# The residual stream of two feed-forward stacks accumulated in PSUM instead of SBUF

## The edit

The two `B` banks become one tensor `BB` whose [feature half, token pair] regions hold the residual itself. The turned normalised x of LN2 and LN4 is written there as matmuls without clearing what other tiles left, and `ffb` adds its products on top (`start=False`) instead of starting anew. `H` is no longer written in the stacks: no whole copies, no update. The parts are read from PSUM with the bias added: high 0 by ScalarE, low 0, high 1 and low 1 by VectorE in this order (`h_parts`). As the bank holds no bias, the second block's parts add the sum of two biases, `b13`. GpSimd no longer takes part in the split. The first parts of a stack are made by feature half (both tiles of a pair at once) instead of by tile, and two products of the adapters move from `B` to `T`.

```diff
...
@@ -187,7 +188,8 @@
         A = [ctx.enter_context(nc.psum_tensor(f"A{i}", [P, S], F32)) for i in range(2)]
         T = ctx.enter_context(nc.psum_tensor("T", [P, KC, S], F32))
-        B = [ctx.enter_context(nc.psum_tensor(f"B{i}", [P, S], F32)) for i in range(2)]
+        BB = ctx.enter_context(nc.psum_tensor("BB", [P, KC, S], F32))
+        B = [BB[:, c] for c in range(KC)]
         XA = ctx.enter_context(nc.psum_tensor("XA", [P, KC, PT], F32))
         XB = ctx.enter_context(nc.psum_tensor("XB", [P, KC, D], F32))
...
@@ -250,10 +252,11 @@
         def norm_bank(r, t):
+            if r in (LN2, LN4):
+
+                return BB[:, :, t * P:(t + 1) * P]
             if r == LN1 and t >= TPP:
                 bank = (flat(XA[:]), flat(XB[:]))[t % TPP]
-            elif r == LN4 or (r == LN2 and t >= TPP):
-                bank = B[t % TPP]
             else:
                 bank = T[:, t % TPP]
             return bank[:, 0:D].rearrange("p (c t) -> p c t", c=KC)
@@ -267,12 +270,20 @@
         def lora_bank(i):
-            return flat3(B[i - 1]) if i in (1, 2) else XB[:]
+            return flat3(T[:, i - 1]) if i in (1, 2) else XB[:]
+
+        def h_bank(j, c):
+
+            return BB[:, c, j * PT:(j + 1) * PT]
         def ffn(use, b):
             return NBLK * use + b
+
+        def h_bias(b, c):
+
+            return col(V_B1, c) if b == 0 else b13[:, c:c + 1]
         def nh(use, b, j):
             return NPAIR * ((NBLK - 1) * use + b) + j
@@ -354,8 +365,7 @@
                     pe.wait_ge(ld["lora"], 16)
                     pe.wait_ge(tr_done, NPAIR)
                 elif i < 3:
-                    for c in range(KC):
-                        pe.wait_ge(x2_done[c], 1)
+                    pe.wait_ge(ti_done, KC * NPAIR)
                 else:
                     pe.wait_ge(wf_done, 1 if i == 3 else i)
                 for c in range(KC):
@@ -365,23 +375,25 @@
             def turn_norm(r, j):
+                into_h = r in (LN2, LN4)
                 for t in tiles(j):
                     pe.wait_ge(ln_norm, NT * r + t + 1)
-                    if r == LN2 and t >= TPP:
-                        pe.wait_ge(wf_done, 3)
-                    elif r != LN1 and t >= TPP:
+                    if into_h and t >= TPP:
+                        pe.wait_ge(n_lo, NT * r + TPP)
+                    elif r == LN3 and t >= TPP:
                         pe.wait_ge(n_lo, NT * r + t - TPP + 1)
-                        if r == LN4:
-                            pe.wait_ge(h_copy[1], t - TPP + 1)
                     elif r == LN2:
-                        pe.wait_ge(ti_done, KC * NPAIR)
+                        for c in range(KC):
+                            pe.wait_ge(x2_done[c], 1)
                     elif r == LN3:
                         pe.wait_ge(g_done, KC * NPAIR * NBLK)
                     elif r == LN4:
                         pe.wait_ge(x_done, NT * 2)
                         pe.wait_ge(lrow_ready, 1)
                     for c in range(KC):
-                        ins = pe.transpose(norm_bank(r, t)[:, c], NRM[:, t, c * P:(c + 1) * P], ident[:])
+
+                        ins = pe.matmul(norm_bank(r, t)[:, c], NRM[:, t, c * P:(c + 1) * P], ident[:], is_transpose=True,
+                                        start=(t == 0 or not into_h), stop=True, skip_group_check=into_h)
                     ins.then_inc(ln_turn, 1)
...
@@ -514,7 +526,7 @@
                         if t == TPP * j:
                             if f % NBLK == 0 and j == 0:
                                 if use == 0:
-                                    pe.wait_ge(h_copy[use], TPP)
+                                    pe.wait_ge(wf_done, 3)
                                 else:
                                     pe.wait_ge(n_lo, NT * (LN3 + 1))
                             else:
@@ -532,27 +544,22 @@
                     pe.wait_ge(wf_hi, 2 * b + 2)
                     pe.wait_ge(wf_lo, 2 * b + 2)
                 slot = W_FF0 + 2 * b + 1
-                n = nh(use, b, j)
-                if b == 0 and j == 0:
-                    pe.wait_ge(h_copy[use], NT)
-                else:
-                    pe.wait_ge(h_done, KC * n)
                 for m in range(KC):
                     for k in range(KC):
                         pe.wait_ge(g_hi, KC * (NPAIR * f + j) + k + 1)
                         for wp in range(2):
-                            pe.matmul(B[m][:, 0:PT], W[:, slot, wp, k, m * P:(m + 1) * P], GH[j][:, k, :],
-                                      start=(k == 0 and wp == 0), stop=False)
+                            pe.matmul(h_bank(j, m), W[:, slot, wp, k, m * P:(m + 1) * P], GH[j][:, k, :],
+                                      start=False, stop=False, skip_group_check=True)
                     for k in range(KC):
                         pe.wait_ge((g_lo0, g_lo1)[k], NPAIR * f + j + 1)
-                        ins = pe.matmul(B[m][:, 0:PT], W[:, slot, 0, k, m * P:(m + 1) * P], GL[j][:, k, :],
-                                        start=False, stop=(k == KC - 1))
+                        ins = pe.matmul(h_bank(j, m), W[:, slot, 0, k, m * P:(m + 1) * P], GL[j][:, k, :],
+                                        start=False, stop=(k == KC - 1), skip_group_check=True)
                     ins.then_inc(b_mm, 1)
             def ffb_tokens_begin(use, j, i):
                 if j == 0:
-                    pe.wait_ge(h_done, KC * NPAIR * (NBLK - 1) * (use + 1))
+                    pe.wait_ge((h_lo0, h_lo1)[i], NPAIR * (NBLK - 1) * (use + 1))
                 elif use == 0:
                     pe.wait_ge(lru_done, 1)
                     pe.wait_ge(wf_done, NLIN)
@@ -727,11 +734,10 @@
                     act.wait_ge(ln_turn, NT * r + t + 1)
                     act.activation(HH[j][:, :, i * P:(i + 1) * P], norm_bank(r, t), ACT.Identity).then_inc(n_hi, 1)
-            def norm_whole(j):
-
-                for i, t in enumerate(tiles(j)):
-                    act.wait_ge(n_lo, NT * LN2 + t + 1)
-                    act.activation(H[j][:, :, i * P:(i + 1) * P], norm_bank(LN2, t), ACT.Identity).then_inc(h_copy[0], 1)
+            def h_start_high(r, j, c):
+
+                act.wait_ge(ln_turn, NT * r + TPP * (j + 1))
+                act.activation(HH[j][:, c], h_bank(j, c), ACT.Identity).then_inc(n_hi, 1)
             def conv_out(j):
@@ -809,8 +815,8 @@
             def h_high(use, b, j):
                 n = nh(use, b, j)
-                act.wait_ge(h_done, KC * n + 1)
-                act.activation(HH[j][:, 0], H[j][:, 0], ACT.Identity).then_inc(h_hi0, 1)
+                act.wait_ge(b_mm, KC * n + 1)
+                act.activation(HH[j][:, 0], h_bank(j, 0), ACT.Identity, bias=h_bias(b, 0)).then_inc(h_hi0, 1)
             def ff_gelu(use, b, j):
                 f = ffn(use, b)
@@ -849,10 +855,11 @@
                 dequant(i)
             ln_squares(LN2, 0)
             weight_high(0)
-            norm_high(LN2, 0)
+            for c in range(KC):
+                h_start_high(LN2, 0, c)
             ln_squares(LN2, 1)
             weight_high(1)
-            norm_whole(0)
+            act.wait_ge(bias_sum, 1)
             for i in BY_POOL[NEARLY:]:
                 dequant(i)
@@ -862,12 +869,10 @@
                         ff_squares(use, b, j)
                         if (use, b, j) == (0, 0, 0):
                             for i in range(TPP):
-                                norm_high(LN2, 1, (i,))
+                                h_start_high(LN2, 1, i)
                                 ff_norms(use, b, j, (i,))
                         else:
                             ff_norms(use, b, j)
-                        if (use, b, j) == (0, 0, 0):
-                            norm_whole(1)
                         if use == 0 and (b, j) == (NBLK - 1, 1):
                             ln_squares(LN3, 0, (0,))
                         if b and j == 0:
...
@@ -1002,16 +1003,7 @@
                 for b in range(NBLK):
                     for j in range(NPAIR):
                         ff_rstds(use, b, j)
-                        if b == NBLK - 1:
-                            if j == 0:
-                                h_low(use, b - 1, 1)
-                            beside(b, j)
-                        else:
-                            beside(b, j)
-                            if b and j == 0:
-                                h_low(use, b - 1, 1)
-                            elif j:
-                                h_low(use, b, 0)
+                        beside(b, j)
                         if not g_low_on_dve(use, b, j):
                             g_low(use, b, j)
@@ -1084,17 +1076,17 @@
                 for i, t in enumerate(tiles(j)):
                     part = (slice(None), slice(None), slice(i * P, (i + 1) * P))
+                    dve.wait_ge(n_hi, NT * r + t + 1)
+                    low(HL[j][part], norm_bank(r, t), HH[j][part], n_lo)
+
+            def h_start_low(r, j):
+
```

(78 more changed lines are left out.)

## The program it belongs to

```python
x = x + rglru_block(norm(x))          # gated linear recurrence: gelu branch * scan of gates, projected
x = x + ffn(norm(x))
x = x + lru(norm(x))                  # linear, folded into one 256 x 256 matrix and a row
x = x + ffn(norm(x))

def ffn(h):
    for blk in range(3):
        y = qlora_linear(h, 2 * blk)      # 4-bit weights with scales, plus rank-32 product, plus bias
        y = layernorm(y, gamma[blk], beta[blk])
        y = gelu(y)
        y = qlora_linear(y, 2 * blk + 1)
        h = y + h                         # the residual stream that the change concerns
    return h
```

## The kernel as it stood

| | before |
|---|---|
| time, median of 3 runs | 124.92 us (124.84 to 125.02) |
| the profiled execution's own time | 124.69 us |
| its span, slowest core | 122.9 us (cores 121.6 to 122.9) |
| mean granted TensorE clock of the cores | 0.970 to 0.986 |
| PE busy | 110.1 us (90%) |
| DVE busy | 101.5 us (83%) |
| ACT busy | 73.2 us (60%) |
| POOL busy | 57.7 us (47%) |
| chain that ended last | PE 38%, DVE 37%, POOL 8%, issue 7%, ACT 6%, DMA 2% |

### Its profile

One profiled execution on the slowest core, in us unless ns is written; L12 is line 12 of the kernel. 1 busy time (PEld: TensorE's weight loads), 2 busy tenths in 40 slices (PEclk: granted clock), 3 DMA queues, 4 the chain that ended last, 5 costly groups with the idle time before them and its releaser, 6 DMA issues.

```text
span 122.9 us, 2227 instructions; the slowest of 8 cores (121.6 to 122.9 us)
## 1 busy us (share of the span) xinstructions
PE 110.1 (90%) x720; PEld 96.1 (78%) x720; DVE 101.5 (83%) x343; ACT 73.2 (60%) x190; POOL 57.7 (47%) x93
## 2 busy tenths in 40 slices
PE   6999962999996799498999999989998999999991
PEld 6999842999875688397778798866785989998890
DVE  1998999657999999999998869985979887788352
ACT  5002860459990149887678969344459878787720
POOL 6324395000213698787497868621336144434300
PEclk9999997569999999999999999999999999999998
DMA  2799999996000000000000000000000000000023
GB/s 48 170 295 311 273 180 404 385 295 243 19 3 0 5 0 3 0 3 0 0 5 0 0 0 0 5 0 0 0 3 0 0 5 0 3 0 0 0 72 103
DMA packets 3824, 8.70 MB, mean 71 GB/s; under 512 B 570, under 2 KB 1092, under 8 KB 3524
## 3 DMA queue, kind: packets, MB, share of 16 engines
q1 hardware_dynamic: 3812, 8.56, 22.8%
HBM read 8.03 MB, written 0.52 MB: 70 GB/s over the span
## 4 chain that ended last, share of the span: by engine, by line
PE 38%; DVE 37%; POOL 8%; issue 7%; ACT 6%; DMA 2%; POOLq 0%; DVEq 0%
PE A L345 6%; PE B L544 5%; PE A L348 4%; POOL rstd L933 4%; PE T L522 4%; DVE GH L1050 3%; DVE HL L1053 3%; DVE GL L1053 3%; PE B L548 3%; PE T L329 2%; PE B L608 2%; DVE NRM L1081 2%; POOL rstd L939 2%; DMA vec<-vectors 2%; PE A L340 2%
## 5 line engine op out<-in xcount | busy, mean ns | idle before, releaser
L345 PE MATMUL A<-W,HH 128*128 128x256 f32 x120 | 19.8, 285 | 1.1 <-DVE HH L1050 1.1
L939 POOL TENSOR_TENSOR rstd<-ss,mhalf 128x1 f32<-128x1 f32 x24 | 13.8, 591 | 11.0 <-ACT SQ L800 10.9
L345 PEld LDWEIGHTS A<-W,HH 128*128 128x128 f32 x120 | 16.4, 189 | 2.0 <-DVE HH L1050 1.4
L933 POOL TENSOR_TENSOR rstd<-ve,mhalf 128x1 f32<-128x1 f32 x16 | 8.8, 575 | 16.9 <-ACT NRM L720 11.2
L348 PE MATMUL A<-W,HL 128*128 128x256 f32 x60 | 14.3, 308 | 0.3 <-POOL HL L928 0.2
L808 ACT ACTIVATE NRM<-A,rstd 128x256 f32<-128x256 f32 x24 | 11.4, 475 | 3.5 <-POOL rstd L939 3.0
L800 ACT ACTIVATE SQ<-A,root_eps 128x256 f32<-128x256 f32 x24 | 11.3, 474 | 3.6 <-PE A L348 3.4
L819 ACT ACTIVATE G<-T,vec,gam 128x256 f32<-128x256 f32 x24 | 12.2, 559 | 2.1 <-PE T L522 1.4
L928 POOL TENSOR_TENSOR HL<-H,HH 128x256 fp32r<-128x256 f32 x10 | 7.8, 778 | 8.6 <-ACT HH L813 5.4
L1400 DVE SCALAR_TENSOR_TENSOR H<-B,vec,H 128x256 f32<-128x256 f32 x16 | 7.5, 481 | 5.1 <-PE B L548 4.9
L720 ACT ACTIVATE NRM<-X,sbias 128x256 f32<-128x256 f32 x12 | 6.0, 504 | 9.1 <-DVE sbias L1063 9.1
(11 more groups left out here) (240 smaller groups left out, 284.9 us busy)
## 6 DMA issues: line engine op xcount, KB each, us to landing
QI<-q SPq DMA_DIRECT2D x6, 256.0 KB, 15.4
WF<-scales SPq DMA_DIRECT2D x6, 256.0 KB, 15.6
BN<-lru_b SPq DMA_DIRECT2D x1, 1024.0 KB, 13.6
CT<-lru_c SPq DMA_DIRECT2D x1, 1024.0 KB, 15.2
X<-x SPq DMA_DIRECT2D x2, 256.0 KB, 5.7
WFOLD<-w_fold SPq DMA_DIRECT2D x1, 512.0 KB, 6.4
WGATE<-w_gates SPq DMA_DIRECT2D x1, 512.0 KB, 8.0
WP<-w_p SPq DMA_DIRECT2D x2, 256.0 KB, 8.4
```

Of the source, the lines that this page charges most:

```text
L345: pe.matmul(out, hi[:, k, i * P:(i + 1) * P], W[:, slot, wp, k, :], start=(first and wp == 0), stop=False)
L933: pool.tensor_tensor(rstd[:, t:t + 1], ve[:, t:t + 1], mhalf[:], ALU.pow).then_inc(ln_rstd, 1)
L939: pool.tensor_tensor(rstd[:, t:t + 1], ss[:, t:t + 1], mhalf[:], ALU.pow).then_inc(ff_rstd, 1)
```

## A guess before measuring

The prediction took TensorE to bound the second stack, with the last low part's lateness passing through. Its terms +0.8, +0.4 and +0 made +1.2 us, less 0.2 us for copies: 125.9 us, between 124.4 and 127.1 us.

## Timing with the edit

Slower: a run takes 0.87% more time than it did.

The changed kernel takes 125.85 us (125.70 to 126.04, 4 runs) against 124.91 us before: ratio 1.0087, 95% interval 1.0069 to 1.0104. The change made the kernel slower, by 0.94 us. In some executions two of the cores run at a mean clock of 0.81 to 0.83 and take 4 to 6 us longer; the ratios and intervals of this document leave such executions out.

A forecast was written before the change was run, and what follows sets the result against it.

The forecast's parts named there:

- TensorE bounds the second stack; the low part's lateness passes through: Second stack: the chain of waits is almost all TensorE; a later last low part costs time, an earlier gains at most 0.3 us a step.
- 0.2 us a step, +0.8 us: Second stack's four steps: VectorE's serial order behind high 0 ends low 1 0.2 us later each step, +0.8 us.
- +0.4 us at the start of the second stack, as two casts stand where one did: Start of stack two: ScalarE has two casts of 0.39 us instead of one before the last norm's squares, +0.4 us.
- The first stack: nothing net: Stack one: removed update and copies give back perhaps 0.5 us, the serial order takes about as much again, +0 us net.
- Less 0.2 us for the copies ahead of casts: Copies that no longer stand before casts: 0.2 us taken off the sum.
- Strongest way to the other side: the first stack gains more, and the low part comes 0.2 us earlier a step, 124.0 us: Lighter VectorE and freed GpSimd gain more in stack one, low part 0.2 us earlier a step: about 124.0 us; faster 0.22.

## Afterwards

### Why the change made the kernel slower, and where the prediction was right and wrong

**Main cause.** VectorE makes low 0, high 1 and low 1 in this order, and low 0 waits for ScalarE's high 0, so the last part of the residual comes 0.36 us later after the start of high 0 than before (1.90 against 1.54 us). Before, half 1 had no tie to high 0: VectorE updated and split it while ScalarE made high 0 and GpSimd low 0. The next product, its squares, reciprocal root and normalisation hang on that part, so the lateness repeats: a step of the second stack takes 4.49 us instead of 4.13 us, four steps +1.5 us. With high 1 made ahead of low 0 and nothing else altered, the step takes 3.98 us and the kernel 122.68 us instead of 125.85 us, 1.65% faster than the kernel before. The change as a whole is thus a gain; the order gave it away. That the parts are read from PSUM is not the cause: high 1 takes the same 0.48 us in the fast order.

In both orders the step is one turn of the same loop, and its pieces add up to it (us, one step of the second stack on the slowest core):

| | low 0, high 1, low 1 | high 1, low 0, low 1 |
|---|---|---|
| squares to the start of high 0 | 2.11 | 2.12 |
| start of high 0 to the end of low 1 | 1.89 | 1.37 |
| end of low 1 to the next squares | 0.48 | 0.48 |
| step | 4.48 | 3.97 |

Only the middle piece differs. In the second order the chain of waits names TensorE alone, as its own work nearly fills the turn; but it still waits about 0.08 us for low 1 (two matmuls on the low part take 0.32 us, the next two 0.24 us).

**The time.** 125.9 us was forecast and 125.85 us measured. That they are so close is luck: the main mechanism was forecast rightly, but the terms of the sum were off in both directions and cancelled.

**"TensorE bounds the second stack; the low part's lateness passes through."** Right. The chain before was TensorE alone, with two matmuls on the low part that took 0.55 us instead of 0.24 us; after, it runs through ScalarE, GpSimd and VectorE in every step.

**"0.2 us a step, +0.8 us."** Right mechanism, mis-sized: 0.37 us a step, +1.47 us over four. The estimate gave high 1 from PSUM 0.40 us, which is the distance at which the next independent instruction starts; low 1 needs its result and starts 0.51 us behind the start of high 1. ScalarE's high 0 also grew, from 0.41 us to 0.47 us, which the estimate had left at 0.41 us. PSUM as its source is not what made it longer, as the cast without a bias (L740) takes 0.38 us from PSUM; the bias that it now adds is left as the likely reason. VectorE's high 1 took 0.29 us as a cast from SBUF, and takes 0.48 us from PSUM with the bias added. By the Trainium skill, "VectorE: DVE Perf Modes", section "Why PSUM operands drop a tier", a PSUM operand rules out the mode that needs both SBUF read ports; the trace agrees, as the plain cast of a stack's first residual from PSUM takes 0.42 us.

**"+0.4 us at the start of the second stack, as two casts stand where one did."** Right mechanism, about half the size: +0.23 us. Before, the first of the two casts ran while the second tile was being turned; now both run behind it, and the squares of the last norm start 0.54 us after the first of them, where they started 0.31 us after the second. The second cast adds less than its own 0.38 us, because it starts 0.28 us after the first. The stack's first product moves by the same 0.23 us: its squares start 3.14 us after the normalisation of the first pair (88.90 to 92.04), before 2.91 us (89.38 to 92.29).

**"The first stack: nothing net."** Wrong. The changed kernel leads by 1.13 us when the first pair is normalised for the second stack, and the order of the parts cost it as much again: with high 1 ahead of low 0 the second stack's first squares come another 1.24 us earlier. So what the removed work gave back was well over the 0.5 us of the estimate. It gains 0.3 us by the first squares of the first stack, where ScalarE no longer copies the turned x (0.63 us) ahead of them, and more through VectorE. With two updates a pair put back on VectorE as dead work, the lead turns into a lag: the second stack's first squares come at 52.2 us instead of 50.9 us (51.8 us in the kernel before). With GpSimd's subtract put back as dead work nothing was lost; they came 0.35 us earlier, and why is open. The size of VectorE's share is not settled, since the dead updates ran longer than the real ones and each of these two kernels was profiled once. What it was worth that TensorE no longer waits for a low 0 from GpSimd was not tried; the chain before did run through a GpSimd subtract for a weight (1.25 us) and low 0 behind it (0.75 us).

**"Less 0.2 us for the copies ahead of casts."** Not seen as a term of its own: in the second stack, where VectorE made these copies before, the first squares and the second are 3.81 us apart in both kernels. The copy that did count is ScalarE's in the first stack, above.

**Not in the prediction: the clock.** On four of eight cores of the profiled execution the granted clock fell to 1.2 GHz for a stretch right behind a pause of TensorE of 1.9 us (1.7 us before, where no core fell). Eight matmuls took 3.38 instead of 1.89 us, and those cores ended 1.5 us later. With matmuls of zeros in the pause no core fell and all ended alike. In the kernel's time the effect is less sure: the median went from 125.85 to 125.58 us, with overlapping intervals, and with high 1 ahead of low 0 from 122.68 to 121.95 us. The same matmuls in the kernel before changed nothing (124.92 us). The Trainium skill, "TensorE: Matmul & The Clock Gate", section "What's actually happening", says that the array's clock is set by how busy TensorE has been recently; the runs with and without the pause agree, though four of the eight cores had the same pause and kept 2.4 GHz.

**The sum as measured**, on a core without the drop: -1.13 us up to the normalisation in front of the second stack, +0.23 us at its start, +1.47 us in its four steps, -0.03 us behind them, together +0.54 us; the forecast's terms came to +1.0 us. The measured 0.94 us are 0.4 us more than +0.54 us. The clock may be 0.3 us of that, going by the kernel with the zeros; neither that share nor the rest is clear of the scatter.

**"Strongest way to the other side: the first stack gains more, and the low part comes 0.2 us earlier a step, 124.0 us."** Its first half happened (1.1 us up to the second stack). Its second needs high 1 ahead of low 0: then low 1 ends 1.37 us after the start of high 0 instead of 1.54 us, and the step is 0.15 us shorter than before (3.98 against 4.13 us).

### What to carry to other kernels

When an instruction is moved to another engine, look at what it waits for and what stands behind it in that engine's queue: work that is ready (high 1) belongs ahead of work that waits for another engine (low 0). A busy share that falls (VectorE by 9.6 us here) says nothing of the loop that sets the pace; add up one turn of that loop with the full duration wherever the next needs the result, and the shorter distance of starts only where it doesn't. And after a change that moves work out of a pause of TensorE or lengthens it, look at the granted clock behind the pause on all cores.

### What the runs showed of the hardware

- A pause 0.2 us longer (1.9 against 1.7 us) was followed on four of eight cores by a stretch at 1.2 GHz that cost them 1.5 us, and on none before. In the same execution, the other four cores with the same pause kept 2.4 GHz; with high 1 ahead of low 0 two of eight fell. With zeros multiplied in the pause none of eight did, in each of five kernels. That the added 0.2 us is what brings the drop on is not shown.
- A VectorE subtract with both operands in SBUF took 0.84 us beside a GpSimd subtract and 0.41 us without one; one with its first operand in PSUM took 0.48 us with and without it. The Trainium skill, "SBUF — State Buffer", section "Who interferes with whom", says that a VectorE instruction with two SBUF inputs contends with a GpSimd instruction that reads SBUF, and one with at most one SBUF input, outside VectorE's 2-port modes, does not; the kernels with and without the GpSimd subtract agree.
- An independent VectorE instruction of 128 x 256 starts 0.40 us after one that takes 0.48 us (99.45 and 99.85), a dependent one 0.51 us after it (99.85 and 100.36).
- A ScalarE pass over 128 x 256 took 0.41 us from SBUF and 0.38 us from PSUM without a bias, and 0.47 us from PSUM with one. VectorE's cast took 0.29 us from SBUF and 0.42 us from PSUM, and 0.48 us from PSUM with a bias added.
